# One-hots in two buffers, a table in six places, the causal mask by TensorE and a shorter second normalization

## The chip, the cores and the metric

The kernel runs on one core of a Trainium2 chip. The metric is device time in microseconds, lower is better. A core has five engines with queues of their own: PE (TensorE, matmuls), DVE (VectorE), ACT (ScalarE), POOL (GpSimd, here only the issuer of gathers) and SP (SyncE, here only the issuer of transfers), and 16 DMA engines that carry the transfers. Engines wait for each other by semaphores alone.

## What is computed

Two residual layers over four batches of 1536 tokens of width 64. The first is attention over all tokens with 4 heads of width 16 and relative positions. The second draws, for each token and each of 8 heads, 16 of 4096 rows of a memory, averages them into a key and a value, and does causal attention with these:

```python
h = h + attn_rel(layernorm(h))            # 4 heads, q k + shifted q p, softmax, @ Wout
x = layernorm(h)                          # the second normalization
q = x @ Wq
kv_scores, ind = product_key_topk(x)      # 8 heads, 16 of 4096 each
k = einsum("bnhk,bnhkd->bnhd", kv_scores, keys_table[ind])
v = einsum("bnhk,bnhkd->bnhd", kv_scores, values_table[ind])
sim = where(tril, q k, -max)              # causal
h = h + (softmax(sim) @ v) @ Wo
```

## The kernel before

**Rows and slots.** A batch is 12 tiles of 128 tokens. Tile t has t//4+1 blocks of up to 512 causal score columns. `row(r)` lists what is done while the memory of tile r is mixed: twelve slots, each with one unit of attention (four heads of the first layer for tile r+2, then eight heads of the second for tile r-1), steps ahead of it (mostly DVE's) and steps behind it (mostly PE's and ACT's). `pipelined` turns the list into one order that every engine walks: the steps ahead; the scores (`fill`, L619 for the second layer) and maxima of the next unit; the transposes of this unit's probabilities (L630) and ACT's copies of them (L851); `exp` of the next unit (L843); the steps behind; then probs x v of this unit (L646). Nothing is reordered later: an engine that waits holds all that stands behind it. A slot is counted from 0; "unit 6" is the one that slot 6 transposes, and its scores are made in slot 5.

**Two ways to the memory.** Six of the eight heads fetch their rows by indirect DMA: six groups a tile, sixteen gathers a group (L506), two group buffers (`RING = 2`). PE sums a group with weights (`mix`, L767), ACT copies the sum (L895) and then frees the buffer (`rows_free`, L896), for which POOL waits. The other two heads (e = 0, 1) are done densely: DVE makes, in four parts k, one-hots `low` and `high` of the drawn indices (`hot`, L1246 to L1257); PE multiplies them to columns of a weight matrix (`build`, L735), which ACT copies to `spread` (L881); and `apply` multiplies the whole table of 4096 rows with it (L749, 32 products). There is one one-hot buffer: `hot` of part k waits until `build` of part k-1 is through.

**Table.** SP loads it in eight pieces of 256 KB (L447), each into its own place. Piece i of the next table waits until `apply` is done with piece i of this one; the two heads' tables alternate.

**Banks.** Transposes, builds, mixes and probs x v share three PSUM banks in turn (`turned_bank`): each use waits for ACT's copy of the use three before it. Four more banks hold scores.

**Mask and normalization.** In `greatest`, DVE adds `future` (0 or a large negative number) to the diagonal 128 columns of a unit of the second layer (L1077), drains, and takes the maxima (L1083, L1087). After the first layer, `after_attention` sums the heads (`relo`, copied by ACT at L859), adds the residual (L1107) and calls `layer_norm` (L974 to L1005) for one tile: 21 DVE operations, each followed by a drain.

**Opening.** SP loads batch 0, the first table, four tiles (`rot`, `xt`, `h0`), the second table, tile 4 and so on, in this order.

## Time and profile before

| | |
|---|---|
| median of 3 runs | 6799.88 us (6798.77 to 6802.04) |
| the profiled execution | 6781.14 us, its span 6779.5 us |
| mean granted clock of TensorE | 0.844 |
| PE busy | 5154.3 us, 76% |
| DVE busy | 4728.5 us, 70% |
| ACT busy | 2788.4 us, 41% |
| POOL busy | 4401.0 us, 65% |

Busy time leaves out waits on semaphores and the issuing of transfers by SP. POOL's gathers count with the time of the issuing instruction, not of the transfer. The granted clock is a share of full speed, 2.4 GHz; half of it is 1.2 GHz. The span runs from the first to the last instruction; the 1.6 us beyond it lie around it.

### The profile page before, as it was taken

How to read it: one execution, taken by the hardware profiler on the slowest of the kernel's cores; microseconds unless marked ns; L12 is line 12 of the kernel's file. 1: busy time of each engine (PE TensorE's matmuls, PEld its weight loads, DVE VectorE, ACT ScalarE, POOL GpSimd, SP SyncE). 2: the span in 40 equal slices, each digit the busy share in tenths (PEclk: the TensorE clock that was granted, in tenths of full speed). 3: DMA queues.
4: the chain of work that ended last, by engine and by line, in shares of the span. 5: the costliest groups of instructions: out<-in, count | busy, mean ns of one | idle time of the engine just before them, and what ended most of it. 6: DMA issues, size and time to landing. Idle time of an engine off the chain costs nothing.

```text
span 6779.5 us, 148857 instructions
## 1 busy us (share of the span) xinstructions
PE 5154.3 (76%) x45800; PEld 3943.1 (58%) x45800; DVE 4728.5 (70%) x17629; ACT 2788.4 (41%) x8051; POOL 4401.0 (65%) x4629
## 2 busy tenths in 40 slices
PE   4557777887787777788888777787888777788777
PEld 1235656666665665666666566565666565566565
DVE  1357777777776777777677677777777677777762
ACT  0023344444444434444444344444444444344434
POOL 0007777776666677767666677776666677777774
PEclk8668888888898878888898878888889888788878
DMA  5202323223222232222222223222322222222221
GB/s 108 47 24 90 93 80 93 91 77 93 73 85 74 87 93 78 93 88 76 78 86 71 85 82 99 82 91 76 90 75 85 73 91 91 80 90 90 75 90 46
DMA packets 298017, 553.92 MB, mean 82 GB/s; under 512 B 115572, under 2 KB 119668, under 8 KB 296692
## 3 DMA queue, kind: packets, MB, share of 16 engines
q0 software_dynamic: 149024, 308.58, 15.9%
q1 hardware_dynamic: 148214, 235.64, 11.0%
q8 instruction: 405, 6.64, 0.4%
q14 instruction: 374, 3.06, 0.1%
HBM read 535.73 MB, written 8.13 MB: 80 GB/s over the span
## 4 chain that ended last, share of the span: by engine, by line
PE 36%; DVE 18%; POOL 17%; issue 12%; ACT 9%; DVEq 7%; DMA 1%; SPq 0%; ACTq 0%; POOLq 0%
POOL union L506 17%; PE ps L749 7%; PE ps L619 6%; PE ps L646 5%; ACT union L843 5%; PE ps L609 4%; PE ps L630 3%; DVEq L1086 2%; PE ps L767 2%; PE ps L735 2%; PE ps L533 2%; DVE rowpart L1083 2%; DVE union L1254 1%; DVE scratch_v L1198 1%; DVE picked L1200 1%
## 5 line engine op out<-in xcount | busy, mean ns | idle before, releaser
L506 POOL DMA_INDIRECT union<-in_kv,index x4608 | 4387.3, 952 | 1991.2 <-issue 1624.1
L851 ACT ACTIVATE union<-ps 128x512 f32<-128x512 f32 (+3 forms) x1344 | 678.6, 551 | 1410.8 <-PE ps L630 1407.0
L843 ACT ACTIVATE union<-ps,rowmax 128x512 f32<-128x512 f32 (+3 forms) x1344 | 849.1, 645 | 764.9 <-DVE rowmax L1087 459.6
L735 PE MATMUL ps<-union 64*128 64x128 f32 x6144 | 544.8, 326 | 700.7 <-DVE union L1257 344.8
L735 PEld LDWEIGHTS ps<-union 64*128 64x128 f32 x6144 | 470.1, 225 | 770.4 <-issue 768.0
L619 PE MATMUL ps<-kT,q2T 128*128 128x512 f32 (+3 forms) x1536 | 791.2, 647 | 140.8 <-DVE scratch_v L1048 117.0
L646 PE MATMUL ps<-union,v 128*64 128x128 f32 (+1 forms) x9600 | 670.4, 324 | 218.8 <-ACT vT L907 186.7
L630 PEld LDWEIGHTS ps<-ident,union 128*128 128x128 f32 x4800 | 605.7, 150 | 328.3 <-issue 322.6
L1083 DVE TENSOR_REDUCE rowpart<-ps 128x1 f32<-128x512 f32 (+3 forms) x1216 | 731.4, 643 | 74.0 <-PE ps L619 32.0
L749 PE MATMUL ps<-spread,union 128*128 128x128 f32 x6144 | 758.0, 288 | 0.8 <-issue 0.5
L749 PEld LDWEIGHTS ps<-spread,union 128*128 128x128 f32 x6144 | 751.6, 205 | 4.8 <-issue 4.4
L646 PEld LDWEIGHTS ps<-union,v 128*64 128x64 f32 (+1 forms) x9600 | 484.4, 137 | 339.6 <-ACT vT L907 207.1
L630 PE MATMUL ps<-ident,union 128*128 128x128 f32 x4800 | 668.5, 286 | 13.3 <-ACT vT L907 3.6
L609 PE MATMUL ps<-kfeat,union 128*128 128x512 f32 (+3 forms) x1440 | 588.4, 556 | 0.0
L619 PEld LDWEIGHTS ps<-kT,q2T 128*128 128x128 f32 x1536 | 307.7, 232 | 374.8 <-issue 188.0
L767 PE MATMUL ps<-union,band 128*32 128x128 f32 x9216 | 373.0, 312 | 188.5 <-DMA union<-in_kv,index 121.2
L881 ACT ACTIVATE spread<-ps 128x512 f32<-128x512 f32 x768 | 415.2, 597 | 181.4 <-PE ps L735 181.2
L767 PEld LDWEIGHTS ps<-union,band 128*32 128x32 f32 x9216 | 282.5, 124 | 230.7 <-issue 212.2
L1048 DVE TENSOR_TENSOR scratch_v<-ps,rot 64x1024 f32<-64x1024 f32 x96 | 112.7, 1211 | 388.9 <-PE ps L665 388.9
L609 PEld LDWEIGHTS ps<-kfeat,union 128*128 128x128 f32 x1440 | 279.6, 218 | 174.5 <-issue 147.1
L1200 DVE TENSOR_REDUCE picked<-scratch_v 128x32 f32<-128x1600 f32 x192 | 349.4, 1820 | 15.3 <-issue 0.4
L1198 DVE TENSOR_TENSOR scratch_v<-scratch_v,ps 128x1600 f32<-128x1600 f32 x192 | 349.7, 1821 | 14.6 <-issue 0.4
(175 smaller groups left out, 6854.6 us busy)
## 6 DMA issues: line engine op xcount, KB each, us to landing
union<-in_kvd SPq DMA_DIRECT2D x768, 256.0 KB
union<-in_kv,index POOLq DMA_INDIRECT x4608
union<-in_x SPq DMA_DIRECT2D x4, 2048.0 KB, 13.2
union<-in_x SPq DMA_DIRECT2D x4, 1920.0 KB, 21.9
rot<-in_c_rot SPq DMA_DIRECT2D x48, 128.0 KB, 2.6
xt<-xT_scratch SPq DMA_DIRECT2D x48, 32.2 KB
h_scratch<-kT POOLq DMA_DIRECT2D x4, 384.0 KB, 12.8
xT_scratch<-kT POOLq DMA_DIRECT2D x4, 384.0 KB, 3.5
```

Source lines behind the costliest of these rows:

```text
L506: pool.indirect_dma_start(rows[n % RING][:, s, :], None, a["kv"], bass.IndirectOffsetOnAxis(index[t % 2][:, at:at + 1], 0),).then_inc(gath ...
L609: last = pe.matmul(S_ps[:, c:e], qfeat[:, q:q + P], kfeat[:, c:e], start=True, stop=True)
L619: pe.matmul(S_ps[:, bank * BANK:bank * BANK + w], q2T[t % 2][:, h, :], kT[:, h // 2, c:c + w], start=True, stop=True).then_inc(scores_read ...
L630: last = pe.transpose(bank[:, c:c + P], probs[i][:, g * BANK + c:g * BANK + c + P], ident[:])
L646: last = pe.matmul(bank[o:o + (DH1 if kind == "rel" else DH2), 0:P], val, probsT[:, j * P:(j + 1) * P], start=(m < ways), stop=(m + ways > ...
L735: last = pe.matmul(banks[i][:, g * P:(g + 1) * P], low[r, g, :], high[r, g].rearrange("p a c -> p (a c)"), start=True, stop=True)
L749: last = pe.matmul(bank[:, 0:P], table[:, c, :], spread[:, c, :], start=(c == 0), stop=(c == CHUNKS - 1))
L767: last = pe.matmul(bank[width * i:width * (i + 1), 0:P], wide[:, own_at:own_at + width], rows[n % RING][:, s, :], start=(k == 0), stop=(k ...
L843: act.activation(probs[i][:, g * BANK:g * BANK + w], S_ps[:, bank * BANK:bank * BANK + w], ACT.Exp, bias=rowmax[:, i:i + 1], accum_out=tot ...
L851: act.activation(probsT[:, g * BANK:g * BANK + w], bank[:, 0:w], ACT.Copy).then_inc(turned_kept, 1)
L1083: ins = dve.tensor_reduce(rowmax[:, i:i + 1] if len(blocks) == 1 else rowpart[:, i, n:n + 1], S_ps[:, c:c + columns_of(u, g)], AX.X, ALU.m ...
L1198: dve.tensor_tensor(m4, m4, cand_i[:, hs, :].unsqueeze(2).broadcast_to([P, 2, TOPK, NCAND]), ALU.mult)
```

## The change

Five edits. (1) Two one-hot buffers, used by even and odd parts: `hot` of part k waits for `build` of part k-2, and gets one more drain. Every build stands one slot later, and so do both applies: `apply(r, 0)` goes from slot 4 to slot 5, behind `wout` and ahead of `mix(r, 1)`; `apply(r, 1)` from slot 9 to slot 10, so that `mix(r, 3)` now stands ahead of it. (2) The second one-hot buffer lies where a quarter of the table was: the table has six places, piece m goes to place m mod 6 and waits for piece m-6. Pieces 6 and 7 of a table are therefore loaded while its own apply runs. (3) The mask is added by PE: the diagonal 128 columns get their own score product and a second one, identity x `future`, on top; the rest of the block follows. DVE's addition goes; `future` holds -1e30. (4) The second normalization is `norm_rows`, 13 operations with the variance from one pass of statistics. (5) In the opening SP issues the first table behind the four tiles.

```diff
-    future = np.where(j[:, :P] > i, np.float32(LOWEST), np.float32(0)).astype(np.float32)
+    future = np.where(j[:, :P] > i, np.float32(-1.0e30), np.float32(0)).astype(np.float32)
...
-        ([("band", r - 1, 5), ("top", r + 1, 0), ("top", r + 1, 1), ("lows", r, 0), ("hot", r, 0, 0)],
-         [("mixT", r - 1, 4), ("build", r, 0, 0)]),
-        ([("top", r + 1, 2), ("top", r + 1, 3), ("hot", r, 0, 1)], [("build", r, 0, 1), ("mix", r - 1, 5)]),
+        ([("band", r - 1, 5), ("top", r + 1, 0), ("top", r + 1, 1), ("lows", r, 0), ("hot", r, 0, 0)], [("mixT", r - 1, 4)]),
+        ([("top", r + 1, 2), ("top", r + 1, 3), ("hot", r, 0, 1)], [("build", r, 0, 0), ("mix", r - 1, 5)]),
         ([("band", r, 0), ("next", r + 1, 0), ("next", r + 1, 1), ("next", r + 1, 2), ("hot", r, 0, 2)],
-         [("mixT", r - 1, 5), ("build", r, 0, 2), ("wo", r - 2)]),
+         [("mixT", r - 1, 5), ("build", r, 0, 1), ("wo", r - 2)]),
         ([("next", r + 1, 3), ("cand", r + 1), ("store", r - 2), ("hot", r, 0, 3)],
-         [("turnv", r - 1), ("q", r + 3), ("build", r, 0, 3), ("mix", r, 0)]),
-        ([("rot", r + 3), ("band", r, 1), ("second", r + 1, 0)], [("apply", r, 0), ("mixT", r, 0)]),
-        ([("second", r + 1, 1), ("soft", r + 1), ("lows", r, 1), ("hot", r, 1, 0)], [("wout", r + 2), ("build", r, 1, 0), ("mix", r, 1)]),
-        ([("band", r, 2), ("ln", r + 2), ("hot", r, 1, 1)], [("mixT", r, 1), ("build", r, 1, 1)]),
-        ([("pick", r + 1, 0), ("hot", r, 1, 2)], [("xT", r + 2), ("build", r, 1, 2), ("mix", r, 2)]),
-        ([("band", r, 3), ("pick", r + 1, 1), ("hot", r, 1, 3)], [("pkq", r + 2), ("mixT", r, 2), ("build", r, 1, 3)]),
-        ([("sim", r + 2), ("pick", r + 1, 2)], [("apply", r, 1), ("mix", r, 3)]),
-        ([("band", r, 4), ("pick", r + 1, 3), ("weigh", r + 1)], [("mixT", r, 3), ("qT", r)]),
+         [("turnv", r - 1), ("q", r + 3), ("build", r, 0, 2), ("mix", r, 0)]),
+        ([("rot", r + 3), ("band", r, 1), ("second", r + 1, 0)], [("build", r, 0, 3), ("mixT", r, 0)]),
+        ([("second", r + 1, 1), ("soft", r + 1), ("lows", r, 1), ("hot", r, 1, 0)], [("wout", r + 2), ("apply", r, 0), ("mix", r, 1)]),
+        ([("band", r, 2), ("ln", r + 2), ("hot", r, 1, 1)], [("mixT", r, 1), ("build", r, 1, 0)]),
+        ([("pick", r + 1, 0), ("hot", r, 1, 2)], [("xT", r + 2), ("build", r, 1, 1), ("mix", r, 2)]),
+        ([("band", r, 3), ("pick", r + 1, 1), ("hot", r, 1, 3)], [("pkq", r + 2), ("mixT", r, 2), ("build", r, 1, 2)]),
+        ([("sim", r + 2), ("pick", r + 1, 2)], [("build", r, 1, 3), ("mix", r, 3)]),
+        ([("band", r, 4), ("pick", r + 1, 3), ("weigh", r + 1)], [("apply", r, 1), ("mixT", r, 3), ("qT", r)]),
...
-        table = union[:, 4096:8192].rearrange("p (c d) -> p c d", d=P)
+        table = union[:, 4096:7168].rearrange("p (c d) -> p c d", d=P)
         masked = union[:, 13056:14336]
-        low = union[:, 13056:13568].rearrange("p (g l) -> p g l", g=PART)
-        high = union[:, 13568:14080].rearrange("p (g a c) -> p g a c", g=PART, a=4)
-        same = union[:, 14080:14208].rearrange("p (g c) -> p g c", g=PART)
+        one_hots = [(union[:, at:at + 512].rearrange("p (g l) -> p g l", g=PART),
+                     union[:, at + 512:at + 1024].rearrange("p (g a c) -> p g a c", g=PART, a=4),
+                     union[:, last:last + 128].rearrange("p (g c) -> p g c", g=PART))
+                    for at, last in ((13056, 14080), (7168, 14208))]
...
-                n = ND * t + e
                 for i in range(PIECES):
+                    m = (ND * t + e) * PIECES + i
                     c = slice(i * CHUNKS // PIECES, (i + 1) * CHUNKS // PIECES)
-                    if not (isinstance(b, int) and b == 0 and n == 0):
-                        sp.wait_ge(table_free, b * (NT * ND * PIECES) + (n - 1) * PIECES + i + 1)
-                    sp.dma_start(table[:, c, :], a["kvd"][e][:, c, :]).then_inc(table_in[i], 16)
+                    place = slice(m % PLACES * CHUNKS // PIECES, (m % PLACES + 1) * CHUNKS // PIECES)
+                    if not (isinstance(b, int) and b == 0 and m < PLACES):
+                        sp.wait_ge(table_free, b * (NT * ND * PIECES) + m - PLACES + 1)
+                    sp.dma_start(table[:, place, :], a["kvd"][e][:, c, :]).then_inc(table_in[m % PLACES], 16)
 
             def walk_sp(plan, b, at):
                 if plan is OPENING:
                     load_batch(0)
-                    load_table(0, 0, 0)
                     for t in range(4):
                         load_tile(0, t)
+                    load_table(0, 0, 0)
...
-                        pe.matmul(S_ps[:, bank * BANK:bank * BANK + w], q2T[t % 2][:, h, :], kT[:, h // 2, c:c + w],
-                                  start=True, stop=True).then_inc(scores_ready, 1)
+                        at_s = bank * BANK
+                        if g == t % NT // 4:
+                            w -= P
+                            pe.matmul(S_ps[:, at_s + w:at_s + w + P], q2T[t % 2][:, h, :], kT[:, h // 2, c + w:c + w + P],
+                                      start=True, stop=False)
+                            last = pe.matmul(S_ps[:, at_s + w:at_s + w + P], ident[:], future[:], start=False, stop=True)
+                        if w:
+                            last = pe.matmul(S_ps[:, at_s:at_s + w], q2T[t % 2][:, h, :], kT[:, h // 2, c:c + w],
+                                             start=True, stop=True)
+                        last.then_inc(scores_ready, 1)
...
+                        m = (t * ND + e) * PIECES + i
+                        pe.wait_ge(table_in[m % PLACES], b * (NT * ND * PIECES // PLACES * 16) + (m // PLACES + 1) * 16)
+                        for c in range(CHUNKS // PIECES):
+                            at_c, own_c = m % PLACES * CHUNKS // PIECES + c, i * CHUNKS // PIECES + c
+                            last = pe.matmul(bank[:, 0:P], table[:, at_c, :], spread[:, own_c, :],
+                                             start=(own_c == 0), stop=(own_c == CHUNKS - 1))
...
-                        c = uses[0][1] * BANK + t % 4 * P
-                        dve.tensor_tensor(S_ps[:, c:c + P], S_ps[:, c:c + P], future[:], ALU.add)
-                        dve.drain()
+                        stand(dve)
...
+                def norm_rows(src, dst):
+
+                    mean, var, minus, inv, tmp = moments[:, 6:7], moments[:, 7:8], stat[:, 1, 0:1], stat[:, 4, 0:1], stat[:, 5, 0:1]
+                    var_eps, half = stat[:, 2, 0:1], stat_bits[:, 3, 0:1]
+                    dve.bn_stats(moments[:, 0:6], src)
+                    dve.drain()
+                    dve.bn_aggr(moments[:, 6:8], moments[:, 0:6])
+                    dve.drain()
+                    dve.tensor_scalar(var_eps, var, EPS, None, ALU.add)
+                    dve.drain()
+                    dve.tensor_scalar(half, stat_bits[:, 2, 0:1], 1, None, ALU.logical_shift_right)
+                    dve.tensor_scalar(minus, var_eps, -0.5, None, ALU.mult)
+                    dve.drain()
+                    dve.tensor_scalar(stat_bits[:, 4, 0:1], half, -1.0, float(0x5f3759df), ALU.mult, ALU.add)
+                    dve.drain()
+                    for _ in range(3):
+                        dve.scalar_tensor_tensor(out=tmp, in0=inv, scalar=minus, in1=inv, op0=ALU.mult, op1=ALU.mult)
+                        dve.drain()
+                        dve.scalar_tensor_tensor(out=inv, in0=tmp, scalar=1.5, in1=inv, op0=ALU.add, op1=ALU.mult)
+                        dve.drain()
+                    dve.tensor_scalar(dst, src, mean, inv, ALU.subtract, ALU.mult)
...
-                    layer_norm(h1[t % 4][:].unsqueeze(1), tl_n[:], tl_q[:], 1)
+                    norm_rows(h1[t % 4][:], tl_n[:, 0, :])
...
-                    n = (e * PARTS + k) - 1
-                    before = ("build", t, n // PARTS, n % PARTS, 1) if n >= 0 else ("build", t - 1, ND - 1, PARTS - 1, 1)
+                    n = (t * ND + e) * PARTS + k - 2
+                    before = ("build", n // (ND * PARTS), n // PARTS % ND, n % PARTS, 1)
+                    low, high, same = one_hots[k % 2]
                     dve.wait_ge(turned, at("t", plan.t[before][0] + 1 if before in plan.t else 0))
                     stand(dve)
+                    dve.drain()
```

PE in slot 4 of a late row, before: behind the last transposes (L630) stands the apply's first wait for the table (L747) and product (L749).

```order
L630 MATMUL ps<-ident,union 128x128 x4
L583 ISA
L576 ISA
L747 ISA
L749 MATMUL ps<-spread,union 128x128 x4
```

After: the same transposes (now L640) are followed by the wait for a one-hot (L739), a build (L746), the transpose of a mix (L787) and probs x v (L656). L578 and L585 are waits for a bank and for a copy.

```order
L640 MATMUL ps<-ident,union 128x128 x4
L739 ISA
L578 ISA x2
L746 MATMUL ps<-union 128x128 x8
L585 ISA
L578 ISA
L787 MATMUL ps<-ident,union 128x128
L578 ISA
L585 ISA
L656 MATMUL ps<-union,v2 64x128 x2
L585 ISA
```

The apply has left the slot, and a build stands in its place.

PE in slot 5, before: transposes, `wout` (L672), the wait for the next one-hot (L729), a build (L735) and a mix (L767, its waits L758 and L759).

```order
L630 MATMUL ps<-ident,union 128x128 x4
L583 ISA
L576 ISA
L672 MATMUL ps<-wout,raw1 128x64 x4
L729 ISA
L576 ISA x2
L735 MATMUL ps<-union 128x128 x8
L576 ISA
L758 ISA
L759 ISA
L767 MATMUL ps<-union,band1 32x128 x16
```

After: `wout` (now L682) is followed by the copy of the last build (L585), the table's wait (L758) and the apply (L761).

```order
L640 MATMUL ps<-ident,union 128x128 x4
L585 ISA
L578 ISA
L682 MATMUL ps<-wout,raw1 128x64 x4
L585 ISA
L578 ISA
L758 ISA
L761 MATMUL ps<-spread,union 128x128 x4
```

The apply now stands between `wout` and the mix.

SP in the opening, before: behind the batch's last load (`v`, L433) come eight pieces of the table (L447) and then the first tile (L426 to L428).

```order
L433 DMA v<-v_scratch 128x12x64
L447 DMA union<-in_kvd 128x512 x8
L426 DMA rot<-in_c_rot 64x512
L427 DMA xt<-xT_scratch 64x129
L428 DMA h<-h_scratch 128x64
```

After: the tiles follow `v` at once; behind the fourth of them (its three loads stand first here) come two tables, sixteen pieces (L449).

```order
L427 DMA rot<-in_c_rot 64x512
L428 DMA xt<-xT_scratch 64x129
L429 DMA h<-h_scratch 128x64
L449 DMA union<-in_kvd 128x512 x16
L427 DMA rot<-in_c_rot 64x512
```

The first table has moved behind four tiles.

## Rows read from the trace of the kernel before

**Rows 1.** The page's costliest group: line, engine, operation, tiles, count; busy us, mean ns; idle, releaser
```profile
L506 POOL DMA_INDIRECT union<-in_kv,index x4608 | 4387.3, 952 | 1991.2 <-issue 1624.1
```

**Rows 2.** Timeline of POOL: start us, us, engine, line, operation, count, [idle before, releaser]
```profile
3406.99 0.94 POOL L506 DMA_INDIRECT union<-in_kv,index  x1 [4.80 <-ACTq L896]
3408.24 0.94 POOL L506 DMA_INDIRECT union<-in_kv,index  x1 [0.31 <-issue]
```

**Rows 3.** Windows of the gathers of L506: window, us, POOL busy (count), PEclk, DMA share, GB/s
```profile
504.62:1363.46 858.84, 638.45 (x672) 0.83 0.29 89
1363.46:2319.88 956.42, 639.62 (x672) 0.87 0.27 81
...
2936.35:3904.46 968.11, 638.83 (x672) 0.86 0.26 80
...
4517.36:5471.28 953.92, 640.31 (x673) 0.87 0.27 81
...
5961.30:6471.53 510.23, 364.09 (x385) 0.88 0.28 85
```

**Rows 4.** Waits of POOL over the whole span: us in total, times, longest
```profile
POOL union L506 <- ACTq L896: 364.7, 97, 17.2
```

**Rows 5.** Window of one late row: busy PE, PEld, DVE, ACT, POOL, then PEclk, DMA
```profile
3339.58:3477.20 137.62, 111.70 (x1049) 87.09 (x1049) 101.81 (x375) 65.60 (x192) 91.70 (x96) 0.90 0.26 80
```

**Rows 6.** Timeline of PE in that row, slots 4 to 10
```profile
3389.68 7.31 PE L749 MATMUL ps<-spread,union 128*128 128x128 f32 x64
...
3398.28 2.42 PE L619 MATMUL ps<-kT,q2T 128*128 128x256 f32 x6
...
3405.03 1.08 PE L767 MATMUL ps<-union,band 128*32 128x128 f32 x32 [1.26 <-ACT spread L881]
3406.04 1.31 PE L646 MATMUL ps<-union,v 128*64 128x128 f32 x20
...
3414.91 1.16 PE L735 MATMUL ps<-union 64*128 64x128 f32 x16 [4.01 <-DVE union L1257]
3419.45 2.40 PE L646 MATMUL ps<-union,v 128*64 128x128 f32 x20 [3.38 <-ACT vT L907]
3421.78 3.06 PE L619 MATMUL ps<-kT,q2T 128*128 128x256 f32 x6
...
3461.37 1.13 PE L687 MATMUL ps<-wk,wqf 64*128 64x128 f32 x8 [0.23 <-ACT union L851]
```

**Rows 7.** Timeline of DVE in that row, around the second normalization
```profile
3399.01 0.30 DVE L1077 TENSOR_TENSOR ps<-ps,future 128x128 f32<-128x128 f32 x1 [1.53 <-PE ps L619]
...
3406.96 0.22 DVE L978 TENSOR_REDUCE stat<-h 128x1 f32<-128x64 f32 x1
...
3412.26 0.23 DVE L1004 TENSOR_TENSOR tl_n<-tl_n,stat 128x64 f32<-128x64 f32 x1
...
3414.49 0.29 DVE L1077 TENSOR_TENSOR ps<-ps,future 128x128 f32<-128x128 f32 x1
3414.86 1.62 DVE L1083 TENSOR_REDUCE rowpart<-ps 128x1 f32<-128x256 f32 x3
```

**Rows 8.** Timeline of ACT at the same place
```profile
3416.75 0.47 ACT L843 ACTIVATE union<-ps,rowmax 128x256 f32<-128x256 f32 x1 [5.28 <-DVE rowmax L1087]
```

**Rows 9.** The page's DMA issues: tiles, engine, operation, count, KB each, median us to landing
```profile
union<-in_x SPq DMA_DIRECT2D x4, 2048.0 KB, 13.2
...
rot<-in_c_rot SPq DMA_DIRECT2D x48, 128.0 KB, 2.6
```

**Rows 10.** Timeline of SP in the opening
```profile
341.26 5.40 SPq L447 DMA_DIRECT2D union<-in_kvd  x8
```

**Rows 11.** Chain of waits in the opening: start us, us, what
```profile
347.27 6.53 DMA xt<-xT_scratch
```

**Rows 12.** Chain of waits behind the last gather
```profile
6734.92 2.77 PE ps L619 x6
```

**Rows 13.** Window behind a wait of PE, columns as in rows 5
```profile
3419.45:3424.84 5.39, 5.39 (x28) 3.86 (x29) 4.89 (x8) 1.11 (x3) 4.14 (x5) 0.66 0.17 52
```

More of the change, by code:

```diff
@@ L45 @@
 PIECES = 8
+PLACES = 6
 PARTS = 4
@@ L307, in program @@
         embT = kT[0:D, 3, 0:NTOK * P]
-        stat = sb("stat", [P, 6, NT])
+        stat = sb("stat", [P, 6, NT]); moments = sb("moments", [P, 8])
         tl_n = sb("tl_n", [P, 1, D]); tl_q = sb("tl_q", [P, 1, D])
@@ L357, in program @@
         hot_ready = sem("hot_ready")
-        table_in = [sem(f"table_in{i}") for i in range(PIECES)]
+        table_in = [sem(f"table_in{i}") for i in range(PLACES)]
         table_free = sem("table_free")
@@ L730, in build @@
                     banks = [turned_bank(("build", t, e, k, i)) for i in range(2)]
+                    low, high, _ = one_hots[k % 2]
                     stand(pe)
@@ L740, in apply @@
                 def apply(t, e):
-                    n = t * ND + e
                     copied(("build", t, e, PARTS - 1, 1))
@@ L746, in apply @@
                     for i in range(PIECES):
-                        pe.wait_ge(table_in[i], b * (NT * ND * 16) + (n + 1) * 16)
-                        for c in range(i * CHUNKS // PIECES, (i + 1) * CHUNKS // PIECES):
-                            last = pe.matmul(bank[:, 0:P], table[:, c, :], spread[:, c, :], start=(c == 0), stop=(c == CHUNKS - 1))
+                        m = (t * ND + e) * PIECES + i
[4 more added lines that the diff above has]
+                                             start=(own_c == 0), stop=(own_c == CHUNKS - 1))
                         if i < PIECES - 1:
@@ L1242, in hot @@
                 def hot(t, e, k):
-                    n = (e * PARTS + k) - 1
-                    before = ("build", t, n // PARTS, n % PARTS, 1) if n >= 0 else ("build", t - 1, ND - 1, PARTS - 1, 1)
+                    n = (t * ND + e) * PARTS + k - 2
+                    before = ("build", n // (ND * PARTS), n // PARTS % ND, n % PARTS, 1)
+                    low, high, same = one_hots[k % 2]
                     dve.wait_ge(turned, at("t", plan.t[before][0] + 1 if before in plan.t else 0))
                     stand(dve)
+                    dve.drain()
                     g = slice(k * PART, (k + 1) * PART)
```

## The prediction, made before the changed kernel had run

> **What bounds the kernel now.** The page's costliest group comes first, since its idle time misleads: POOL's 4608 gathers are busy for 4387.3 us, with 1991.2 us of idle time before them, most of it "issue" [rows 1]. The timeline of POOL shows what that is: one gather starts 1.25 us after the other, 0.31 us of it issue [rows 2]. That pace is fixed, and 4608 x 1.25 = 5760 us. A tile row has 96 gathers, so it takes 120 us at least.
>
> Next I read the windows of the gathers, cut where the pace changes [rows 3]. The first holds seven rows (672 gathers) in 858.84 us, 122.7 us a row: POOL is the bound there, and a saving on PE, DVE or ACT is not seen. The three windows with the late rows of a batch hold seven rows in 956.42, 968.11 and 953.92 us, which is 97.6, 109.3 and 95.1 us more. The last batch has four such rows in 510.23 us, 19.4 us more. In these windows POOL waits for a free buffer of rows, once 4.80 us [rows 2], in all 364.7 us and 97 times for ACT's queue at L896 [rows 4]. So at most 321 us can be had from faster work on PE, DVE and ACT, all of it in 25 of 48 rows; what is saved in the other 23 is worth nothing.
>
> What fills a late row is seen in one with three blocks of scores, 3339.58 to 3477.20: 137.62 us, PE busy 111.70, DVE 101.81, ACT 65.60 [rows 5]. No engine is full; a chain goes from engine to engine. In the timeline of PE [rows 6] a build at 3414.91 has waited 4.01 us for the one-hot of L1257, and probs x v at 3419.45 another 3.38 us. Both go back to DVE: it normalizes from 3406.96 to 3412.49, makes a one-hot, adds the mask at 3414.49 and only then takes the maxima [rows 7], for which ACT has waited 5.28 us [rows 8].
>
> **Mask on TensorE.** One addition takes 0.29 us, and the first maximum starts 0.37 us after it, at 3414.86 [rows 7]. So 0.37 us per unit leave the way from scores to maximum, 384 times. PE gets one more 128 x 128 product per unit. An apply of 32 such products, each listed as two instructions, takes 7.31 us [rows 6], 0.23 us each; cutting the block's scores in two adds, as an estimate, 0.01 to 0.1 us. I take 0.25 to 0.3 us, up to twice that at a low clock. Where DVE is late (slots 6 to 8) this gains 0.37, where PE is late it costs 0.3. Both are counted in the walk below.
>
> **Second normalization.** 21 operations, 5.53 us from 3406.96 to 3412.49 [rows 7], become 13: some 0.26 us from start to start before, so 13 of them are 3.4 us. The two that make the statistics are not in the trace. They are bounded by the 0.22 us of a sum over 64 columns at L978 and the 0.54 us of each maximum over 256 to 512 columns at 3414.86 [rows 7]; the small ones take 0.235. So 3.1 to 4.5 us stay and 1.0 to 2.4 us go. I take 2.0, near the first row, since the width is 64.
>
> **Builds and applies moved, two one-hots.** I walked the row of [rows 5] slot by slot. (1) In slot 4 the apply of 7.31 us at 3389.68 stands ahead of the scores of unit 6 at 3398.28 [rows 6], for which DVE waits 1.53 us [rows 7]. After, slot 4 has a build of 1.16 us there. Its result takes its bank behind ACT's exp, and the probs x v that follows needs that bank: a new wait of some 1.7 us on PE (exp and copy of a build against the work left), with the next scores queued behind it and DVE's maximum waiting for those; still earlier than the apply. DVE gains its 1.53 us, two masks and the wait of a one-hot for the build just before: 2.5 us. (2) In slot 5 the apply now stands behind wout and ahead of mix. DVE's way from relo to maximum is 2.0 + 0.37 us shorter, but the scores of unit 7 follow 7.31 us of apply, 1.08 of mix and 1.31 of probs x v [rows 6]; PE keeps 1.4 us of the 2.4, and exp of unit 7 comes 3.5 us earlier than before. The 4.01 and 3.38 us of waiting turn into this apply. (3) One-hots that wait for no build and two more masks in slots 6 to 8: 4.6 us. (4) Slots 9 to 11 belong to PE: its only wait there is 0.23 us at 3461.37 [rows 6]. The build that moves in costs 1.16 us, two masks 0.6, the second shared bank (slot 9) some 0.7: 2.5 us are given back. (5) Slots 0 and 1 lose a build, 0.9 us. Net 3.0 us for each of four such rows in a batch; the two rows with two blocks wait about half as much, 1.3; the boundary row 1.5. A batch: 4 x 3.0 + 2 x 1.3 + 1.5 = 16.1 us, three batches 48, the last batch 2.0 for each of four rows, 8 of its 19.4. The drain ahead of each one-hot, 0.08 us eight times a row, lies in DVE's waits.
>
> Queues that are passed: mix of group 1 follows the same PE work as before and mix of group 3 now precedes an apply, so rows come free no later for POOL. SP issues tile loads and the next batch's loads one apply later, some 10 us; their users come a tile row later, so I cost it at nothing, at the boundary at up to 1 us.
>
> **Six places for the table.** Pieces 6 and 7 of a table wait until its own pieces 0 and 1 are used. Five pieces of 0.91 us lie between, 4.57 us. The page gives no landing for 256 KB; 128 KB take 2.6 us and 2048 KB 13.2 [rows 9], so in proportion 3.3 us, with the issue (5.40 / 8 = 0.68 us [rows 10]) 4.0 us, 0.6 us ahead of need. At the lower end it costs nothing; at the upper, a landing of 6.53 us as that of a tile behind 2 MB [rows 11], 2.6 us for each apply. I take nothing, since both pieces are the first in a series and lie nearer to the 128 KB.
>
> **Opening.** SP issues eight pieces for 5.40 us ahead of the first tile [rows 10], which then takes 6.53 us to land, on the chain that ends last [rows 11]. With the tiles first the 5.40 go whole; of the 6.53 between nothing and 3.9 (2.6 stay, [rows 9]); I take 2.0. The normalizations of two tiles lie on the chain as well, 2 x 2.0. Together 11.4 us.
>
> **Tail.** Behind the last gather PE is the chain, as the piece at 6734.92 shows [rows 12]: scores, transposes and probs x v without a break. Eight masks there cost 2 us.
>
> **Sum.** 48 + 8 + 11.4 - 2 = 65.4 us less. The profiled execution took 6781.14 us (span 6779.5), 18.7 us under the median of three runs, 6799.88; 65.4 less on the median is 6734 us.
>
> **Rivals.** A: late rows give their waits back whole, and the clock stays up. In 3419.45 to 3424.84, right behind the wait of 3.38 us, the granted clock is 0.66, against 0.90 for the row [rows 5, 13]; probs x v and scores take 2.40 + 3.06 us there, and 1.31 + 2.42 at 3406.04 and 3398.28 [rows 6], 1.73 us less. A three-block row then gains 4.01 + 3.38 + 1.73 = 9.1 us, a two-block row 3.7 (half of the two waits), a batch 4 x 9.1 + 2 x 3.7 + 1.5 = 45, in all 3 x 45 + 8 + 9.4 = 153: 6647 us. For it: both waits have one cause. Against: in step 2 the apply takes their place. The Trainium skill, "TensorE: Matmul & The Clock Gate", Part 1, has the throttled clock as the default state, which activity releases; by that rule fewer waits of PE would leave more of a row at 2.4 GHz, and the trace agrees, with its 0.66 behind a wait.
>
> B: PE takes back in slots 9 to 11 all that slots 4 to 8 gain, as the masks add 2.4 us to a row's work; only opening, boundary and tail count: 11.4 + 4.5 - 2 = 14 us less, 6786. For it: the PE without waits in slots 9 to 11. Against: PE is idle for 25.9 us of the row [rows 5].
>
> C, slower: PE is the bound of the late rows in truth, its waits being echoes of its own lateness. Then masks cost 8 x 0.25 to 0.5 us and the two shared banks 2 x 1.7, so 5.4 to 7.4 us in each of 22 late rows: 119 to 163, less 9.4 for opening and tail, 6909 to 6953. It decides once what DVE gains up to slot 8 is under 5.4 us and is given back behind it. Against: ACT's 5.28 us stand in a chain that this change shortens.
>
> D, slower: pieces 6 and 7 land more than 3.9 us after their issue. With 2.6 us on each of 44 applies in late rows 114 us come on top of 6734: 6848.
>
> **How the numbers follow.** Forecast (30 to 125 us less) 0.55, A 0.14, B 0.19, C 0.08, D 0.04. The range of 6645 to 6805 leaves out C, D and the half of A beyond its middle, 0.19 in all; it holds B and a late piece of up to 1.6 us per late apply. A measurement of this kernel can tell some 0.2%, 13.6 us, from no change. Forecast, A and half of B are faster, 0.78; the other half of B but 0.01 is no change, 0.09; C, D and that rest are slower, 0.13.
>
> **What would show it.** In the windows of the gathers seven light rows stay at 859 us and the late seven fall by 16 us. In the timeline of PE the 4.01 us are gone and an apply stands there, with no wait inside it for a table piece. DVE shows 13 operations in some 3.5 us from h to the one-hot. The first tile is issued 5.4 us earlier. I am wrong if late rows grow, if PE waits for table pieces, or if the light rows move.

## The result, and the profile after

| | before | after |
|---|---|---|
| median | 6800.92 us (6798.77 to 6802.04, 4 runs) | 6692.58 us (6688.44 to 6699.38, 4 runs) |
| the profiled execution | 6781.14 us | 6688.44 us |
| mean granted clock | 0.844 | 0.861 |

The ratio is 0.9853, 95% interval 0.9839 to 0.9868: 1.47% or about 108 us faster (93 us between the two profiled executions). That is inside the range and inside the band given for the forecast (30 to 125 us), beyond its middle of 65. How the parts add up is another matter: the rows below and the experiments show that much of it did not come from where the forecast had put it.

The gathers of after on the page, to be read against [rows 1] (line, engine, operation, count; busy, mean ns; idle before, releaser), and then POOL's wait against [rows 4] (us in total, times, longest):

```profile
L508 POOL DMA_INDIRECT union<-in_kv,index x4608 | 4399.1, 955 | 1887.4 <-issue 1616.9
```

```profile
POOL union L508 <- ACTq L909: 269.3, 68, 17.0
```

Windows of the gathers of after, cut at the same gathers as [rows 3] (window, us, POOL busy, granted clock, DMA share, GB/s):

```profile
489.67:1344.94 855.27, 639.97 (x672) 0.84 0.31 89
1344.94:2286.95 942.01, 641.29 (x673) 0.89 0.29 82
...
2899.89:3845.34 945.45, 643.44 (x673) 0.89 0.29 82
4459.87:5397.57 937.70, 642.25 (x673) 0.89 0.29 82
5885.74:6376.81 491.07, 366.06 (x385) 0.91 0.31 88
```

The first gather starts at 489.67 instead of 504.62, 15 us earlier; 2.8 us of this lie ahead of every edit (see Opening, below). The seven light rows hardly move, at 855 us instead of 859. The late windows lose 14, 23 and 16 us, and the last batch's four rows 19, all that they had above the light pace. Behind the last gather 66.7 us are left instead of 65.0.

The seven rows of a late window are of three kinds: two with two blocks, four with three, and one at the boundary, where the attention of the next batch's first tile is done. Their windows, each from a row's first gather to the next row's, in sum over three batches (us, POOL busy; mean POOL busy): six two-block rows, twelve three-block rows and three boundary rows, of before and then of after:

```profile
sum 790.70, POOL 548.93; mean POOL 91.49
sum 1678.18, POOL 1096.06; mean POOL 91.34
sum 409.60, POOL 273.74; mean POOL 91.25
```

```profile
sum 745.46, POOL 550.95; mean POOL 91.82
sum 1654.48, POOL 1100.50; mean POOL 91.71
sum 425.20, POOL 275.52; mean POOL 91.84
```

A two-block row lost 7.5 us (forecast 1.3), a three-block row 2.0 (forecast 3.0), and a boundary row grew by 5.2 (forecast 1.5 less).

The late row of [rows 5], same tile, after (window, us; busy PE, PEld, DVE, ACT, POOL; granted clock, DMA share, GB/s):

```profile
3279.05:3417.42 138.37, 113.41 (x1082) 90.27 (x1081) 98.41 (x359) 65.98 (x192) 90.15 (x96) 0.91 0.28 79
```

This one is no shorter: 138.4 against 137.6 us. A late row with two blocks (this one is counted from one exp of the first layer to the same a tile later, before and then after, columns alike) is:

```profile
3056.87:3190.17 133.30, 106.85 (x984) 81.72 (x983) 98.84 (x366) 59.66 (x168) 93.41 (x98) 0.87 0.27 83
```

```profile
3013.51:3142.65 129.14, 108.15 (x1016) 85.01 (x1015) 95.43 (x350) 59.72 (x168) 92.71 (x97) 0.89 0.30 85
```

It has lost 4.2 us. The timeline of PE in the three-block row, slots 1 to 6 (start, us, engine, line, operation, tiles, [idle before, releaser]), against [rows 6]:

```profile
3301.19 1.48 PE L656 MATMUL ps<-union,v 128*16 128x128 f32 x24 [4.09 <-ACT spread L894]
...
3337.90 1.16 PE L746 MATMUL ps<-union 64*128 64x128 f32 x16 [0.34 <-ACT union L864]
...
3343.16 2.40 PE L656 MATMUL ps<-union,v 128*64 128x128 f32 x20 [3.85 <-ACT spread L894]
...
3351.58 7.36 PE L761 MATMUL ps<-spread,union 128*128 128x128 f32 x64
3358.88 1.08 PE L780 MATMUL ps<-union,band 128*32 128x128 f32 x32
3359.89 1.31 PE L656 MATMUL ps<-union,v 128*64 128x128 f32 x20
...
3365.71 1.16 PE L746 MATMUL ps<-union 64*128 64x128 f32 x16 [0.72 <-ACT union L864]
3368.14 1.31 PE L656 MATMUL ps<-union,v 128*64 128x128 f32 x20 [1.27 <-ACT vT L920]
```

Of the waits of 4.01 and 3.38 us of before, 0.72 and 1.27 us are left, and the apply stands in slot 5, as forecast. In their place probs x v (L656) waits 4.09 us in slot 1 and 3.85 us in slot 4 for L894, ACT's copy of a build. The timeline of ACT at the second of these shows why (columns alike):

```profile
3340.64 0.47 ACT L856 ACTIVATE union<-ps,rowmax 128x256 f32<-128x256 f32 x1 [2.40 <-DVE rowmax L1098]
...
3342.43 1.09 ACT L894 ACTIVATE spread<-ps 128x512 f32<-128x512 f32 x2
```

The build was done at 3339; its copy stands in ACT's queue behind an exp that itself waits for DVE's maximum. The waits of PE over the whole span (us in total, times, longest), of before and then of after (L1293 is the one-hot, L920 a copy of a mix, as L907 was before), show the same exchange:

```profile
PE ps L735 <- DVE union L1257: 344.8, 81, 7.8
...
PE ps L646 <- ACT vT L907: 186.7, 86, 4.2
...
PE ps L646 <- ACT spread L881: 31.6, 41, 1.3
```

```profile
PE ps L656 <- ACT spread L894: 187.6, 94, 4.1
...
PE ps L656 <- ACT vT L920: 45.8, 42, 2.6
...
PE ps L746 <- DVE union L1293: 8.7, 7, 3.7
...
PE ps L761 <- DMA union<-in_kvd: 0.5, 2, 0.2
```

Of the wait for the one-hot, 345 us, 9 are left. Probs x v waits for copies of builds for 188 us instead of 32, but for copies of mixes for 46 instead of 187: in all 233 us instead of 218. It waited for ACT's copies before as well; what is new is which copy comes last. The last line is the table: two waits, 0.5 us, in 96 applies, so PE hardly waits for any of the six places.

The normalization in the timeline of DVE of after, against [rows 7]:

```profile
3356.07 0.23 DVE L1116 BATCH_NORM_STATS2 moments<-h 128x6 f32<-128x64 f32 x1
...
3359.00 0.32 DVE L1132 TENSOR_SCALAR tl_n<-h,moments,stat 128x64 f32<-128x64 f32 x1
3359.72 0.29 DVE L1286 TENSOR_TENSOR union<-dense,ps 128x128 f32<-128x128 f32 x1 [0.40 <-issue]
...
3362.22 0.42 DVE L1094 TENSOR_REDUCE rowpart<-ps 128x1 f32<-128x256 f32 x1 [0.77 <-PE ps L628]
```

It takes 3.25 us, 2.28 less than the 5.53 of before, and behind the one-hot DVE waits 0.77 us for scores that PE delivers behind the apply.

### The profile page after: what moved, and what is told of

Its sections match the earlier page's. It is cut to its first block, busy times and chain, and to the rows that moved or that the text cites. A ratio compares the mean times of both kernels' runs of the same rounds, so it can differ in the third digit from the quotient of the medians.

```text
span 6686.4 us, 150729 instructions
## 1 busy us (share of the span) xinstructions
PE 5209.3 (78%) x47144; PEld 4055.7 (61%) x47144; DVE 4559.3 (68%) x16861; ACT 2781.5 (42%) x8051; POOL 4412.8 (66%) x4629
## 4 chain that ended last, share of the span: by engine, by line
PE 33%; POOL 24%; DVE 15%; issue 14%; ACT 7%; DVEq 5%; DMA 1%; SPq 0%; ACTq 0%; POOLq 0%
POOL union L508 24%; PE ps L761 6%; PE ps L656 5%; PE ps L628 4%; ACT union L856 4%; PE ps L611 3%; PE ps L780 2%; DVE rowpart L1094 2%; PE ps L640 2%; DVEq L1097 2%; PE ps L535 2%; PE ps L801 1%; PE ps L746 1%; PE ps L624 1%; DVE scratch_v L1169 1%
## 5 line engine op out<-in xcount | busy, mean ns | idle before, releaser
L656 PE MATMUL ps<-union,v 128*64 128x128 f32 (+1 forms) x9600 | 649.6, 320 | 244.8 <-ACT spread L894 187.6
L640 PEld LDWEIGHTS ps<-ident,union 128*128 128x128 f32 x4800 | 590.1, 147 | 284.7 <-issue 278.8
L746 PE MATMUL ps<-union 64*128 64x128 f32 x6144 | 504.1, 308 | 315.5 <-ACT union L864 129.0
L761 PE MATMUL ps<-spread,union 128*128 128x128 f32 x6144 | 720.8, 279 | 0.7 <-DMA union<-in_kvd 0.5
L761 PEld LDWEIGHTS ps<-spread,union 128*128 128x128 f32 x6144 | 709.2, 195 | 3.6 <-issue 2.1
L656 PEld LDWEIGHTS ps<-union,v 128*64 128x64 f32 (+1 forms) x9600 | 463.2, 134 | 370.5 <-ACT spread L894 216.7
L746 PEld LDWEIGHTS ps<-union 64*128 64x128 f32 x6144 | 434.1, 210 | 394.7 <-issue 394.6
L640 PE MATMUL ps<-ident,union 128*128 128x128 f32 x4800 | 652.6, 282 | 7.0 <-ACT spread L894 4.2
L628 PE MATMUL ps<-kT,q2T 128*128 128x512 f32 (+3 forms) x1344 | 609.0, 581 | 2.5 <-ACT union L856 2.5
L611 PE MATMUL ps<-kfeat,union 128*128 128x512 f32 (+3 forms) x1440 | 606.0, 569 | 0.0
L894 ACT ACTIVATE spread<-ps 128x512 f32<-128x512 f32 x768 | 414.5, 595 | 128.3 <-PE ps L746 126.7
L1227 DVE TENSOR_TENSOR scratch_v<-ps,fin_pos 128x1600 f32<-128x1600 f32 x192 | 348.9, 1817 | 0.4 <-issue 0.2
## 6 DMA issues: line engine op xcount, KB each, us to landing
rot<-in_c_rot SPq DMA_DIRECT2D x48, 128.0 KB
```

Of the source, the lines that this page charges most:

```text
L611: last = pe.matmul(S_ps[:, c:e], qfeat[:, q:q + P], kfeat[:, c:e], start=True, stop=True)
L628: last = pe.matmul(S_ps[:, at_s:at_s + w], q2T[t % 2][:, h, :], kT[:, h // 2, c:c + w], start=True, stop=True)
L640: last = pe.transpose(bank[:, c:c + P], probs[i][:, g * BANK + c:g * BANK + c + P], ident[:])
L656: last = pe.matmul(bank[o:o + (DH1 if kind == "rel" else DH2), 0:P], val, probsT[:, j * P:(j + 1) * P], start=(m < ways), stop=(m + ways > ...
L746: last = pe.matmul(banks[i][:, g * P:(g + 1) * P], low[r, g, :], high[r, g].rearrange("p a c -> p (a c)"), start=True, stop=True)
L761: last = pe.matmul(bank[:, 0:P], table[:, at_c, :], spread[:, own_c, :], start=(own_c == 0), stop=(own_c == CHUNKS - 1))
```

## Experiments

Ratios are to the kernel before, run on the same chip; 0.001 is 6.8 us. The changed kernel's 0.9853 is the mark. Sums by kind of row, counted as above, come from one profiled execution of each kernel.

**One edit undone.** The diffs are against the changed kernel.

```diff
-                    norm_rows(h1[t % 4][:], tl_n[:, 0, :])
+                    layer_norm(h1[t % 4][:].unsqueeze(1), tl_n[:], tl_q[:], 1)
```

> The changed kernel with one edit undone: the second normalization has 21 operations again. Theory of the prediction: 2 us of DVE per tile, of which a late row keeps about 0.6 to 1 because an apply of PE stands beside it, and 4 us in the opening: 6705 to 6720 us. Rival: the normalization is on the chain of every late row whole and carries most of the gain: 2 to 2.4 us in 22 to 25 rows and 4 in the opening, 6745 to 6760.

Measured 6761.67 us, 0.9966 (0.9954 to 0.9979): 77 us lost of the 108. The prediction's theory, 12 to 27 us, falls; the rival, 52 to 67, comes nearest and is still low. By kind of row the sums are 768.9, 1679.8 and 433.4 us: 3.9 us more than in the changed kernel for a two-block row, 2.1 for a three-block row and 2.7 for a boundary row.

```diff
-                            last = pe.matmul(S_ps[:, at_s + w:at_s + w + P], ident[:], future[:], start=False, stop=True)
...
-                        stand(dve)
+                        c = uses[0][1] * BANK + t % 4 * P
+                        dve.tensor_tensor(S_ps[:, c:c + P], S_ps[:, c:c + P], future[:], ALU.add)
+                        dve.drain()
```

(The scores of a block are one product again as well.)

> The changed kernel with one edit undone: the causal mask is added by DVE again, before the maxima. Theory of the prediction: the mask is worth little by itself, 0.37 us gained per unit where DVE is late and 0.3 us lost where PE is late, so the kernel stays at 6680 to 6710 us (changed kernel 6693). Rival 1: the shorter way from scores to maximum carries much of the gain; with 0.37 us back in eight units of some 22 late rows it is 6730 to 6760. Rival 2: three-block rows are bound by PE, which then has 8 x 0.25 us less in each of 12: 6660 to 6675.

Measured 6726.87 us, 0.9917 (0.9901 to 0.9934): 43 us lost, the first rival's size; the theory, that the mask is worth little by itself, falls.

```diff
-        ([("rot", r + 3), ("band", r, 1), ("second", r + 1, 0)], [("build", r, 0, 3), ("mixT", r, 0)]),
-        ([("second", r + 1, 1), ("soft", r + 1), ("lows", r, 1), ("hot", r, 1, 0)], [("wout", r + 2), ("apply", r, 0), ("mix", r, 1)]),
+        ([("rot", r + 3), ("band", r, 1), ("second", r + 1, 0)], [("apply", r, 0), ("mixT", r, 0)]),
+        ([("second", r + 1, 1), ("soft", r + 1), ("lows", r, 1), ("hot", r, 1, 0)], [("wout", r + 2), ("build", r, 1, 0), ("mix", r, 1)]),
...
```

> The changed kernel with the builds and applies in the slots they had before; both one-hot buffers, the six places, the mask on PE and the short normalization stay. Theory of the prediction: the moved apply takes the place of waits of 4.0 and 3.4 us and brings most of the gain in late rows, so 40 to 55 us are lost: 6733 to 6750. Rival: the move only exchanges waits, as probs x v now waits 3.9 and 4.1 us behind the copy of a build in slots 4 and 1, so nothing is lost: 6680 to 6700, or three-block rows even get shorter.

Measured 6719.2 us, 0.9913 (0.9888 to 0.9937); its four runs lie between 6696 and 6737, wider than any other kernel's. The loss is 41 us, between 24 and 57: at the low edge of the theory's 40 to 55, and the rival, that nothing is lost, falls. The three losses add to some 160 us, more than the whole gain of 108: the edits need each other.

**One edit, or some, alone.** Against the kernel before, `norm_rows` alone:

```diff
-                    layer_norm(h1[t % 4][:].unsqueeze(1), tl_n[:], tl_q[:], 1)
+                    norm_rows(h1[t % 4][:], tl_n[:, 0, :])
```

> The kernel before with the short normalization alone. Theory after the run without it (77 us lost): 2.3 us of DVE stand whole on the chain of every late row, and 4 to 10 us on that of the opening, so alone it brings 50 to 70 us: 0.990 to 0.993. Rival: it needs the other edits, since the one-hot and its build then wait for the build before; alone it brings the opening and a part of the late rows, 10 to 30 us: 0.9955 to 0.9985.

Measured 6704.37 us, 0.9885 (0.9867 to 0.9903): 78 us, three quarters of the whole change, on the theory's side and beyond its size. Its first gather starts at 497.2, 7.4 us earlier than before, of which 2.8 lie ahead of the edit. Then the mask on PE and the opening's order on top of it, with one buffer, eight places and the old slots:

```diff
+                    load_table(0, 0, 0)
...
+                            last = pe.matmul(S_ps[:, at_s + w:at_s + w + P], ident[:], future[:], start=False, stop=True)
...
+                    norm_rows(h1[t % 4][:], tl_n[:, 0, :])
```

> The kernel before with three of the five edits: mask on PE, short normalization, first table behind the four tiles. One one-hot buffer, eight places, and builds and applies in their old slots stay. Theory of the prediction: the moved builds and applies carry most of the gain of late rows, so these three alone reach 0.992 to 0.996 of the kernel before (10 to 18 us of opening, and some 10 to 30 in late rows). Rival, after the run with the old slots: buffers and slots are worth little, so three parts reach 0.985 to 0.989, the ratio of the whole change (0.9853) or nearly so.

Measured 6704.55 us, 0.9885 (0.9863 to 0.9907): as the rival said, and the value of the normalization alone. The order shortens the opening by 7.6 us more (below), so the mask on PE in the old slots is worth nothing that can be told within the interval, 15 us to either side. Next what is left of the changed kernel without mask and normalization:

```diff
...
-                        stand(dve)
...
+                        dve.tensor_tensor(S_ps[:, c:c + P], S_ps[:, c:c + P], future[:], ALU.add)
...
-                    norm_rows(h1[t % 4][:], tl_n[:, 0, :])
+                    layer_norm(h1[t % 4][:].unsqueeze(1), tl_n[:], tl_q[:], 1)
```

> The changed kernel with mask on DVE and with the long normalization: left are the two one-hot buffers, the moved builds and applies, the six places and the order of the opening. Theory of the prediction: the moves bring most of the gain by themselves, 30 to 50 us in late rows and 5 to 7 in the opening: 0.9915 to 0.995 of the kernel before. Rival, after the first runs: the moved apply only changes places with waits, and DVE, which still normalizes and masks for as long, holds the rows: 0.998 to 1.003, the opening's 5 to 10 us being all that is gained.

Measured 6809.53 us against 6795.11, 1.0017 (1.0005 to 1.0029): the prediction's theory falls. The moves alone are no gain, although the opening is shorter in it (first gather at 494.9, 9.7 us earlier, of which 2.8 lie ahead of the edits). By kind of row the sums are 783.1, 1702.5 and 433.5 us: a two-block row is 1.3 us shorter than before, a three-block row 2.0 longer and a boundary row 8.0 longer. The second late window (columns as in [rows 3]; before 968.11, after 945.45) of this kernel and then of the normalization alone:

```profile
2957.21:3926.26 969.05, 642.58 (x673) 0.88 0.29 80
```

```profile
2915.34:3864.87 949.53, 638.90 (x672) 0.87 0.29 82
```

PE's waits in the kernel with the moves alone:

```profile
PE ps L648 <- ACT spread L886: 256.8, 102, 4.6
...
PE ps L738 <- DVE union L1287: 8.8, 5, 3.9
```

Of the wait for the one-hot 8.8 us are left in it (before 344.8), yet the window has its old length: PE waits 257 us for the copies of builds instead.

Next the slots and the mask are undone together:

```diff
-        ([("rot", r + 3), ("band", r, 1), ("second", r + 1, 0)], [("build", r, 0, 3), ("mixT", r, 0)]),
+        ([("rot", r + 3), ("band", r, 1), ("second", r + 1, 0)], [("apply", r, 0), ("mixT", r, 0)]),
...
-                        stand(dve)
...
+                        dve.tensor_tensor(S_ps[:, c:c + P], S_ps[:, c:c + P], future[:], ALU.add)
...
```

> The changed kernel with the old slots and with mask on DVE; two one-hot buffers, six places, the short normalization and the order of the opening stay. It closes a table of four: new slots and mask on PE 0.9853, old slots and mask on PE 0.9913, new slots and mask on DVE 0.9917. Theory: the mask on PE pays only with the new slots, since three parts without them were no better than the normalization alone (both 0.9885), so this is equal to the run with old slots and mask on PE: 0.988 to 0.993. Rival: both edits count for themselves, 0.006 each, and this is at 0.996 to 0.999.

Measured 6715.83 us, 0.9902 (0.9878 to 0.9925), as the theory said. The table of four, all with the short normalization, two buffers and six places:

| | mask on DVE | mask on PE |
|---|---|---|
| old slots | 0.9902 (0.9878 to 0.9925) | 0.9913 (0.9888 to 0.9937) |
| new slots | 0.9917 (0.9901 to 0.9934) | 0.9853 (0.9839 to 0.9868) |

Neither edit is worth anything that can be told without the other; together they are worth 0.005, 33 us.

**The price of the mask's product.** The product is done twice:

```diff
+                            pe.matmul(S_ps[:, at_s + w:at_s + w + P], ident[:], future[:], start=False, stop=False)
                             last = pe.matmul(S_ps[:, at_s + w:at_s + w + P], ident[:], future[:], start=False, stop=True)
```

> The changed kernel with the mask's product done twice, which leaves the values below the diagonal as they are. It prices the product on PE. Theory of the prediction: 0.25 to 0.3 us on each unit whose scores PE delivers late, some half of 8 in a late row, and 8 in the tail: 25 rows x 4 x 0.25 + 2 = 27 us more, 6710 to 6725 (0.988 to 0.990). Rival: PE has waits in every slot that take the product in, so only the tail sees it: under 6 us, 0.985 to 0.9865.

Measured 6741.4 us, 0.9931 (0.9914 to 0.9947): 53 us more, twice the theory. Spread over 25 late rows of 8 units that is 0.26 us per unit, about one product of 0.23 us [rows 6]. By kind of row the sums are 747.6, 1679.8 and 427.9 us: a two-block row pays almost nothing, and a three-block row 2.1 us, 0.26 for each of its 8 units. So in a three-block row not half of the products show in the time but all of them. (The profiled execution of this kernel is 33 us above that of the changed kernel, less than the 53 of the medians.)

**The new wait.** If the wait of probs x v for the copy of a build behind the exp costs time, then builds ahead of the exp must shorten late rows:

```diff
             order.append(("turn", u))
+            order += [s for s in between if s[0] == "build"]
             if begun:
                 order.append(("exp", units[n + 1]))
-        order += between
+        order += [s for s in between if s[0] != "build" or not u]
```

> The changed kernel with each build, and ACT's copy of it, ahead of the exp of the next unit instead of behind it. Theory: probs x v waits in slots 1, 4 and 9 because the copy of the build stands behind an exp that itself waits for the maximum; ahead of it the waits of 4.1, 3.9 and 0.6 us go, of which 1 to 3 us per late row show in the time: 6630 to 6675. Rival: the next scores need the banks that the same exp frees, so PE waits for the exp anyway and the copies delay it by 1.1 us in eight slots of a row: 6695 to 6800.

Measured 6520.49 us, 0.9612 (0.9596 to 0.9628): 164 us faster than the changed kernel, far beyond the 18 to 63 that were expected, and the fastest kernel of this study. Its second late window of gathers, and then its three-block row, columns as in [rows 3] and [rows 5]:

```profile
2843.82:3730.11 886.29, 639.78 (x672) 0.92 0.32 87
```

```profile
3198.20:3326.20 128.00, 110.99 (x1081) 85.99 (x1080) 97.97 (x359) 65.76 (x193) 95.74 (x101) 0.93 0.32 89
```

Its PE and its ACT in slot 4 of that row (timelines):

```profile
3254.94 1.31 PE L657 MATMUL ps<-union,v 128*64 128x128 f32 x20 [0.47 <-ACT spread L895]
```

```profile
3254.21 1.09 ACT L895 ACTIVATE spread<-ps 128x512 f32<-128x512 f32 x2 [0.82 <-PE ps L747]
3255.32 0.47 ACT L857 ACTIVATE union<-ps,rowmax 128x256 f32<-128x256 f32 x1
```

The copy now goes ahead of the exp (3254.21, then 3255.32), the wait of 3.85 us is 0.47, the row takes 128.0 us instead of 138.4, and seven late rows take 886 us, 31 above seven light ones of the changed kernel. By kind of row the sums are 735.2, 1505.8 and 417.0 us: the three-block rows, 12.4 us shorter each than in the changed kernel, are where the gain lies.

The same edit with the old slots, and in the kernel before:

```diff
-        ([("rot", r + 3), ("band", r, 1), ("second", r + 1, 0)], [("build", r, 0, 3), ("mixT", r, 0)]),
+        ([("rot", r + 3), ("band", r, 1), ("second", r + 1, 0)], [("apply", r, 0), ("mixT", r, 0)]),
...
+            order += [s for s in between if s[0] == "build"]
...
```

> The changed kernel with each build and its copy ahead of the next exp, and with builds and applies in the slots they had before. Theory: the build stands ahead of the exp without waiting only if its one-hot was made a slot earlier, which is what the moved slots give; in the old slots PE and ACT wait for the one-hot of the same slot, and the gain of build_first (0.961) shrinks to 0.975 to 0.99. Rival: only the order on ACT counts and the slots do not: 0.958 to 0.965.

Measured 6588.81 us, 0.9721 (0.9702 to 0.9741): with builds ahead of the exp the new slots are worth 0.011, 74 us. The expectation named the right direction, and its size was a little too large.

```diff
+            order += [s for s in between if s[0] == "build"]
...
```

> The kernel before with one edit: each build and its copy ahead of the next exp. Theory: with one buffer the one-hot of a slot is made after the build before it and the build waits for it ahead of the exp, so the exp comes later: 1.00 to 1.02. Rival: three-block rows are bound by ACT's order in the kernel before as well, and the edit brings 2 to 3%: 0.97 to 0.98.

Measured 6636.74 us, 0.9793 (0.9771 to 0.9815): the theory, that this order would cost time with one buffer, falls. The kernel before was held by ACT's order too, and two lines in it would have brought more than the whole change. So the 164 us are not the price of the copies of builds alone: in the kernel before probs x v waits for them for 32 us in all, and the same two lines still bring 141. Last, `wout` and its copy ahead of the exp as well:

```diff
-            order += [s for s in between if s[0] == "build"]
+            order += [s for s in between if s[0] in ("wout", "build")]
...
```

> The version with each build ahead of the next exp, and with wout and its copy ahead of the exp as well. Theory: in slot 5 DVE waits 1.8 us for relo because its copy stands behind an exp of 1.9 us; ahead of it the normalization starts earlier by that, and a late row loses up to 1.8 us, 0 to 30 us in all on the 6520 of build_first (0.9612): 0.957 to 0.961. Rival: the exp, 0.4 us later, is the chain, and it is the same or slower: 0.961 to 0.964.

Measured 6526.36 us, 0.9616 (0.9597 to 0.9634): no difference from 0.9612 that can be told.

## Why the prediction was right, and where it was wrong

**The bound** was right: light rows hardly moved (859 to 855 us), nearly all of the rest lies in the opening and the late rows, and the last batch came down to the pace of the gathers.

**Second normalization**: sized at 2.0 us and measured at 2.28; its statistics cost 0.23 us, the lower bound that was taken. But step 2 gave it only a share, since PE would keep 1.4 us of the DVE's gain behind the apply. That is seen in the three-block row (DVE waits 0.77 us for scores), but it is not what the time shows: undone with the moves in place it costs 77 us, 2.1 us of the 2.28 in each three-block row, so PE keeps almost nothing there. Alone it brings 78 us, some 5 in the opening and 73 in late rows. Spread over 25 rows that is 2.9 us each, more than was cut; in the profiled execution it is 1.7 us for a three-block row and 4.5 for a two-block row (sums 1657.6 and 763.9). Why a two-block row gains more than the cut is not shown.

**Builds and applies moved**: the step that failed. The walk gave the normalization at most 1.0 of its 3.0 us a row and most of the rest to the moves; beside the other edits they are worth 41 us, but alone they bring nothing (1.0017). The walk saw the new wait behind the copy of a build in slot 4 but sized it at 1.7 us, as exp and copy alone; it is 3.85, because the exp waits 2.40 us for the maximum first. It did not see the same wait in slot 1 at all (4.09 us), where it counted a gain of 0.9. The waits of 4.01 and 3.38 us were real, and most of them went; in the kernel with the moves alone, where DVE normalizes and masks for as long as before, PE waits for ACT's copies instead. The boundary row, put at 1.5 us less, is 5.2 us longer, and 8.0 with the moves alone; the two runs with the slots put back have it at 404 to 405 us for three, below the 409.6 of before, so the slots cost it, by a way that was not followed. The traces do not say why the mask pays only in the new slots either; the runs show that it does, and the cause is left open.

**Mask**: near nothing by itself, as said (three parts against the normalization alone), but 43 us with the new slots. Its product costs the full 0.26 us on every unit of a three-block row, where half was counted, and almost nothing in a two-block row. With the mask on DVE again a two-block row is 2.4 us longer and a three-block row 0.7 (sums 759.9 and 1663.4): 0.7 us is near what 8 times 0.37 less 8 times 0.26 leave, so in three-block rows both prices seem to be on the chain.

**Six places**: nothing, as taken; the wait for pieces is 0.5 us in all. **Opening**: 12.1 us against 11.4. The first gather is 15.0 us earlier, but SP issues the first load of the batch, which no edit touches, 2.8 us earlier in this execution; in the others it lies between 335.2 and 341.7, whatever the edits. It stands here for before, after, the normalization alone and the three parts (timelines of SP: start us, us, line, operation):

```profile
340.09 0.49 SPq L432 DMA_DIRECT2D kfeat<-k_scratch  x1
337.27 0.49 SPq L433 DMA_DIRECT2D kfeat<-k_scratch  x1
337.33 0.49 SPq L432 DMA_DIRECT2D kfeat<-k_scratch  x1
341.74 0.49 SPq L432 DMA_DIRECT2D kfeat<-k_scratch  x1
```

From there to the first gather (504.62, 489.67, 497.2 and 494.0) it is 164.5, 152.4, 159.9 and 152.3 us. So the normalizations are worth 4.6 us against 4, and the order 7.6 against 7.4. The chain of after shows the tile's load (start us, us, what) with 5.52 us where [rows 11] have 6.53:

```profile
339.23 5.52 DMA xt<-xT_scratch
```

It was issued 1.96 us after the first load of the batch instead of 7.18. **Tail**: 1.7 us more against 2 taken.

**Rivals.** B, that PE takes the gain back, comes nearest in the three-block rows (2.0 us shorter on average, the one above no shorter). What it left out is that the two-block rows and the last batch keep theirs. What A expected of late rows was reached in another kernel: with the copies of builds ahead of the exp the three-block row is 9.6 us shorter than before (A had 9.1), the clock of the late window is 0.92, and 264 us are gained. How much of that is the clock is not separated. In the changed kernel a half-clock stretch stands behind the waits of slots 1 and 4. Windows of after (columns as in [rows 5]): from the probs x v of slot 1 on; from that of slot 4 on; from the latter up to the next transposes; and the same work in slot 5, also up to the next transposes:

```profile
3301.19:3304.00 2.81, 2.81 (x30) 2.25 (x31) 2.66 (x23) 0.81 (x3) 1.88 (x2) 0.50 0.18 47
3343.16:3348.80 5.64, 5.64 (x29) 4.28 (x30) 3.68 (x19) 1.47 (x7) 4.12 (x6) 0.50 0.21 52
3343.16:3349.65 6.49, 6.49 (x30) 4.60 (x31) 4.37 (x20) 1.47 (x7) 4.97 (x6) 0.55 0.22 55
3359.89:3363.62 3.73, 3.73 (x34) 2.56 (x31) 2.57 (x6) 0.57 (x3) 2.16 (x3) 1.00 0.49 164
```

C and D did not happen.

So the sum came out in its band by luck as well, because errors of opposite sign met: most of 48 us was given to moves that alone bring nothing, and the normalization, put at 4 us in the opening and a part of those 48, brings 78 alone. Its size was right, and what PE was to take back of it was not. By rows the 48 us were met, with 53, but as 45 in the two-block rows (7.8 forecast) and 24 in the three-block rows (36), less 16 in the boundary rows, which were to gain 4.5.

## What to carry to other kernels

A wait that ends on an engine says who came last, not what would be saved: when in the kernel with the moves alone the one-hot's wait of 345 us went down to 9, the time did not get shorter. When a step is moved, follow its copy on the next engine too: the copy takes a place in that queue, and a result that is ready waits there behind an instruction that is not. Before steps are moved from slot to slot, try the order within a slot: here two lines were worth 141 us in the kernel before and 164 on top of a change that brought 108. And before a first event is compared between two executions, look when the last thing that no edit touches took place: 2.8 of the opening's 15.0 us lay ahead of it.

## What the runs showed of the hardware

Statistics of 64 columns and their aggregation take about as long as the other small operations of DVE here, 0.22 us for a sum over 64 columns [rows 7] (line, count; busy us, mean ns; idle before):

```profile
L1116 DVE BATCH_NORM_STATS2 moments<-h 128x6 f32<-128x64 f32 x48 | 10.9, 228 | 5.1 <-issue 1.0
L1118 DVE BATCH_NORM_AGGREGATE moments<-moments 128x2 f32<-128x6 f32 x48 | 8.7, 182 | 3.5
```

After PE's wait of 3.85 us the granted clock of the next 5.64 us is 0.50, the lower level of 1.2 GHz; after the wait of 4.09 us it is 0.50 for 2.81 us at least. Probs x v and the scores of one unit, which take 3.73 us at 1.00 (2.4 GHz) behind the apply's 7.36 us of work, take 6.49 us behind the wait of 3.85: this wait is followed by another 2.8 us lost.
